# Ranking the last pair of tiles inside the block loop, and splitting the block weights while attention drains

## The chip, the cores and the metric

The kernel runs on one core of one Trainium2 chip. The metric is the device time of one execution in microseconds (us). A core has TensorE (PE, with its weight loads PEld), VectorE (DVE), ScalarE (ACT), GpSimd (POOL) and SyncE (SP), which here only issues transfers.

## What is computed

Two layers over 2048 rows of 256 numbers, each an attention and an expert layer, all in float32. The change concerns the end of the second layer:

```python
x = x + _L1_xattn_ref(_layernorm(x), ctx_2048, ...)          # 16 heads, 4 kv heads, rope, softmax
x = x + _L1_ffn_ref(_layernorm(x), gate_w, w_gate, w_up, w_down)

def _L1_ffn_ref(...):            # H=256, F=176, 8 experts, top 2
    logits = x @ gate_w
    topw, sel = top_k(softmax(logits), 2); topw = topw / topw.sum()
    y_e = (silu(x @ w_gate[e]) * (x @ w_up[e])) @ w_down[e]
    out = sum over the two chosen experts of topw * y_e
```

## The kernel before

The 2048 rows are 16 tiles of 128 rows, which stay in on-chip memory as `x_all`. The second attention (`second_attention`) works in 64 steps, four per tile, eight per pair of tiles (`BODY1` = 8). `Turns` runs a function `step(i, j)` on every engine: three pairs unrolled, then a loop, then the last pair and a drain of some more steps unrolled. A step does work of several ages: it projects step u, scores step u−4, turns the probabilities of u−5, multiplies the values of u−6 and projects the output of u−7 (L1641 to L1698). So attention itself is through at step 70, seven after the last projection.

After a pair's output the same steps rank its rows for the experts, with lags counted from the pair's first step: moments at 12 and 15, aggregation at 16, normalisation and TensorE's turn at 17, the gate's logits at 18, ranking at 19, choosing and TensorE's counting at 20, placing and GpSimd's scatter into the DRAM tensor `picked_rows` at 21. The rows go to eight experts' regions in blocks of 128. Tiles 0 to 11 are one group with their own blocks, tiles 12 to 15 another; `count_blocks` and `place_blocks` (15 small VectorE operations) turn a group's totals into each block's expert and first row. The last pair's lags end at step 77, so the drain is 14 steps:

```python
turn = Turns(BODY1, STEPS1, 14, 3)
...
turn.run(act, step)                      # then the weights
for n, (whole, high, _) in enumerate(weights.pieces): ...
    nc.scalar.copy(high, whole).then_inc(weights_high, 1)
```

The expert weights are loaded by SyncE when the last projections are through (they take the place of the attention's weights). TensorE multiplies in a reduced format, so every number is split in a high part and a low rest. The four pieces of the weights (two of 128x2816 for gate and up, two of 88x2048 for down) are copied by ScalarE (L1884, high) and subtracted by VectorE (three pieces, L2089) or GpSimd (one, L1608) after the 78 steps. Counting the first group's blocks is at step 74.

The attention is one program block: no engine begins the second expert layer (`second_ffn`) before all have left it. There, 46 blocks run: SyncE loads 128 rows (L1396), TensorE turns them (L2193), multiplies gate and up (L2213), turns the gated product (L2221) and multiplies down (L2231); ScalarE and VectorE copy, split and gate; SyncE stores the result over the rows (L2158). The first group's 31 blocks run first. GpSimd gathers each row's two results (L2183), VectorE adds them with their weights (L2308, L2311), and SyncE stores the tile (L2162). Group 1 is counted by VectorE in blocks 4 and 6, the two gate weights come from an exponent at block 8, and the first eleven output tiles are issued by SyncE inside its loop of loads and stores.

Each engine takes its instructions in the order written; semaphores alone hold engines to each other.

Of the kernel before, what the change touches and what calls it, by code (L numbers as in the profile page):

```python
# [1275 lines left out]
PARTS = 16640  # L1276


class Routes:
# [3 lines left out]
    def __init__(self, s, o_w):  # L1283
# [6 lines left out]
        self.ones = room[:, 3840:3904].bitcast(BF)  # L1290
        self.upto = room[:, 3904:3968].bitcast(BF)
        self.earlier = room[:, 3968:4032].rearrange("p (e f) -> p e f", e=E1)
        self.job = room[:, 4032:4032 + GROUP_JOBS[0]]
        self.step = room[:, 4064:4064 + FIRST_TILES]
# [3 lines left out]
        self.log_var = s.sb("b_log_variance", [P, 2, 1])  # L1298
        self.rstd = s.sb("b_rstd", [P, 2, 1])
        self.place0 = room[:, 1280:1296].rearrange("p (a e) -> p a e", a=2)  # L1300
        self.logits = room[:, 1296:1312].rearrange("p (a e) -> p a e", a=2)
        self.rank = room[:, 1312:1328].rearrange("p (a e) -> p a e", a=2)
        self.hot = room[:, 1328:1360].rearrange("p (a n e) -> p a n e", a=2, n=2)
        self.best_of = room[:, 1360:1392].rearrange("p (a n e) -> p a n e", a=2, n=2)
# [5 lines left out]
        self.where = room[:, 1392:1408].rearrange("p (a e) -> p a e", a=2)  # L1310
        self.slot_of = room[:, 1408:1440].rearrange("p (a n e) -> p a n e", a=2, n=2)
        self.slot_f = room[:, 1440:1444].rearrange("p (a n) -> p a n", a=2)
# [5 lines left out]
        self.first_row = s.sb("b_first_row", [P, JOBS], I32)  # L1318


class BlockWeights:
# [3 lines left out]
    def __init__(self, whole, parts, high):  # L1325
        gu = lambda a: a.rearrange("p (e f) -> p e f", e=E1)
        n, m = E1 * 2 * HID1, E1 * D
        whole_gu = [gu(parts[:, k * n:(k + 1) * n]) for k in range(2)]
        high_gu = [gu(parts[:, 2 * n:3 * n]), gu(high[:])]
        d = [gu(parts[0:HALF1, 3 * n + k * m:3 * n + (k + 1) * m]) for k in range(4)]  # L1330
        self.gate_up = [high_gu, whole_gu]
        self.down = [d[2:4], d[0:2]]
        self.load_gate_up = [gu(whole[:, k * n:(k + 1) * n]) for k in range(2)]
        self.load_down = [gu(whole[0:HALF1, 3 * n + k * m:3 * n + (k + 1) * m]) for k in range(2)]
        piece = [*zip(self.load_gate_up + self.load_down, high_gu + d[2:4], whole_gu + d[0:2])]
        self.pieces = [piece[n] for n in (0, 2, 3, 1)]


POOL_PIECES1 = (1,)


def count_blocks(nc, dve, r, g, room, made_sem):

# [18 lines left out]
def place_blocks(nc, dve, r, g, room, made_sem):  # L1362

    cells = lambda lo, *shape: room[:, lo:lo + int(np.prod(shape))]
# [44 lines left out]
def second_attention(nc, ctx_in, rows, ctx_loaded, x_all, stats, mean_var, rstd, ident, q_parts, kv_parts, q_w, kv_w, o_parts, tables, mask,  # L1409
                     gate_w, routes, weights, picked, picked_zeroed, scattered, load_weights, gu_loaded, d_loaded, weights_low,  # L1410
                     block_rows, rows_ready, jobs_made, spent, live):
# [3 lines left out]
    with ExitStack() as ctx:  # L1415
# [60 lines left out]
        stats_done = s.sem("b_stats_done")  # L1476
        var_done = s.sem("b_var_done")
        log_var = s.sem("b_log_var")
        rstd_ready = s.sem("b_rstd_ready")
        picked_ready = s.sem("b_xn_ready")  # L1480
        picked_turned = s.sem("b_xn_turned")
        xnT_ready = s.sem("b_xnT_ready")
        logits_done = s.sem("b_logits_done")
        logits_kept = s.sem("b_logits_kept")
        ranking = s.sem("b_ranking")
        marking = s.sem("b_marking")
        marked = s.sem("b_marked")
# [40 lines left out]
        with nc.Block() as block:  # L1528

            @block.sync  # L1530
            def _(sp):
# [5 lines left out]
                for n in range(2):  # L1537
                    sp.wait_ge(projected[n], STEPS1)
# [947 lines left out]
```

## Time and profile before

| | |
|---|---|
| median of 3 runs | 1330.74 us (1329.98 to 1332.22) |
| profiled execution, own time | 1331.49 us |
| its span, first to last instruction | 1329.7 us |
| mean granted TensorE clock | 0.946 of full speed |
| busy share of the span | PE 88%, PEld 73%, DVE 67%, ACT 62%, POOL 57% |
| attention's last update of x | ends at 1160.40 us |
| second expert layer's first matmul (a transpose) | 1191.28 us |

A busy share is an average over stages. The stretch from 1160 to 1191 us is the one the change works in.

### The profile page before, as it was taken

The numbers are of one execution on the slowest core, as the hardware profiler recorded it, in microseconds if no ns is written. First come the engines' busy times: TensorE is split into PE (matmuls) and PEld (weight loads), VectorE is DVE, ScalarE is ACT, GpSimd is POOL, SyncE is SP. The second block draws the span as 40 slices with busy tenths as digits, with TensorE's granted clock in tenths as the row PEclk, the third lists the DMA queues.
The fourth block names the chain that finished last, engine by engine and source line by source line (L and its number), as shares of the span: only waits on it lengthen the run. The fifth ranks groups of instructions, "written<-read, shape, count | busy, mean of one in ns | idle before, by whom it ended". The sixth has DMA issues, their size and how long they took to land. (4 is left out here: it accounts for less than half of the span.)

```text
span 1329.7 us, 32401 instructions
## 1 busy us (share of the span) xinstructions
PE 1166.0 (88%) x9966; PEld 972.7 (73%) x9966; DVE 893.8 (67%) x2008; ACT 826.1 (62%) x2790; POOL 756.7 (57%) x672
## 2 busy tenths in 40 slices
PE   2999999999999759897079999999999999829993
PEld 2777777777777659675058999989898998718982
DVE  3777877777787556322856778778787878544454
ACT  0988888888889433233357666666666666435551
POOL 2788888888887141000655567675766667340045
PEclk9999999999999769899599999999999999959997
DMA  7912211211210314021200000000000000512355
GB/s 234 312 51 70 75 47 50 92 47 47 89 54 2 97 40 148 20 60 53 74 9 5 5 5 25 6 21 4 20 4 20 20 1 17 147 42 86 116 163 168
DMA packets 76175, 84.61 MB, mean 64 GB/s; under 512 B 7126, under 2 KB 71613, under 8 KB 75830
## 3 DMA queue, kind: packets, MB, share of 16 engines
q1 hardware_dynamic: 71478, 70.98, 17.0%
q0 software_dynamic: 4608, 12.52, 3.1%
q8 instruction: 46, 0.75, 0.3%
q14 instruction: 43, 0.35, 0.1%
HBM read 46.06 MB, written 37.49 MB: 63 GB/s over the span
## 5 line engine op out<-in xcount | busy, mean ns | idle before, releaser
L364 POOL TENSOR_TENSOR probs<-probs,rden 128x1024 f32<-128x1024 f32 x128 | 242.4, 1894 | 67.4 <-DVE rden L594 60.3
L527 ACT ACTIVATE probs<-ps_s,neg_max 128x256 f32<-128x256 f32 x512 | 240.3, 512 | 0.5 <-DVE neg_max L575 0.3
L1641 PE MATMUL a_ps_p<-second_parts,a_rowsT_high 128*128 128x512 f32 x512 | 174.4, 422 | 3.6 <-DVE a_sin L1915 2.1
L1569 POOL TENSOR_TENSOR a_cos<-a_cos,a_sin 128x512 f32<-128x512 f32 x96 | 124.7, 1299 | 69.1 <-DVE a_sin L1915 68.3
L575 DVE TENSOR_REDUCE neg_max<-ps_s 128x4 f32<-128x1024 f32 x128 | 155.4, 1214 | 5.0 <-PE ps_s L431 5.0
L1821 ACT ACTIVATE a_probs<-a_ps_s,a_neg_max 128x128 f32<-128x128 f32 x256 | 90.5, 366 | 109.3 <-DVE a_neg_max L1922 109.3
L431 PEld LDWEIGHTS ps_s<-ctx_split,q_split 64*128 64x128 f32 x1536 | 106.1, 190 | 49.1 <-issue 44.8
L462 PE MATMUL ps_o<-o_w,ctx_T 128*64 128x256 f32 x1024 | 138.8, 392 | 0.6 <-ACT heads L542 0.6
L431 PE MATMUL ps_s<-ctx_split,q_split 64*128 64x256 f32 x1536 | 135.1, 306 | 1.8 <-ACT probs L527 1.8
L527 ACT ACTIVATION_READ_ACCUMULATOR probs<-ps_s,neg_max 128x1 f32 x512 | 124.8, 244 | 0.0
L1579 POOL TENSOR_TENSOR a_probs<-a_probs,a_rden 128x512 f32<-128x512 f32 x64 | 66.8, 1043 | 91.9 <-DVE a_rden L1928 91.8
L1572 POOL TENSOR_TENSOR a_cos<-a_cos,a_inv_rms 128x512 f32<-128x512 f32 x96 | 100.5, 1047 | 7.5
L1641 PEld LDWEIGHTS a_ps_p<-second_parts,a_rowsT_high 128*128 128x128 f32 x512 | 89.0, 191 | 17.3 <-issue 2.9
L1641 PE MATMUL a_ps_p<-second_parts,a_rowsT_low 128*128 128x512 f32 x256 | 101.5, 396 | 0.0
L2183 POOL DMA_INDIRECT e_got<-picked_rows,b_slot x32 | 32.5, 1017 | 103.8 <-DMA picked_rows<-e_y 89.5
L462 PEld LDWEIGHTS ps_o<-o_w,ctx_T 128*64 128x64 f32 x1024 | 62.2, 136 | 35.2 <-ACT o_w L536 1.0
L582 DVE COPY o_w<-ps_pT 128x512 f32<-128x512 f32 x128 | 85.9, 671 | 1.8 <-PE ps_pT L448 1.8
L448 PE MATMUL ps_pT<-ident,probs 64*128 64x64 f32 x2048 | 85.7, 222 | 1.5 <-DVE o_w L582 1.5
L568 DVE TENSOR_TENSOR q_split<-ps_q,q_split 128x256 fp32r<-128x256 f32 x128 | 53.4, 417 | 49.1 <-ACT q_split L520 48.9
L536 ACT COPY o_w<-ps_pT 128x512 f32<-128x512 f32 x128 | 81.3, 635 | 3.8 <-PE ps_pT L448 3.8
L448 PEld LDWEIGHTS ps_pT<-ident,probs 64*128 64x128 f32 x2048 | 80.3, 139 | 3.1 <-issue 2.7
L1905 DVE TENSOR_REDUCE a_mean_sq<-a_square 128x4 f32<-128x512 f32 x96 | 65.4, 681 | 23.7 <-ACT a_square L1792 23.0
(313 smaller groups left out, 3153.8 us busy)
## 6 DMA issues: line engine op xcount, KB each, us to landing
picked_rows<-zero SPq DMA_DIRECT2D x16, 1152.0 KB, 5.1
a_rows<-picked_rows SPq DMA_DIRECT2D x46, 128.0 KB, 2.0
picked_rows<-e_y SPq DMA_DIRECT2D x46, 128.0 KB, 1.7
w<-L_ffn_W SPq DMA_DIRECT2D x4, 1408.0 KB, 11.8
ctx_twice<-ctx SPq DMA_DIRECT2D x32, 128.0 KB, 2.8
x_all<-x SPq DMA_DIRECT2D x4, 512.0 KB, 5.4
ctx_tile<-ctx SPq DMA_DIRECT2D x16, 128.0 KB, 2.1
w<-L_ffn_W SPq DMA_DIRECT2D x2, 1024.0 KB, 14.2
```

Source lines behind the costliest of these rows:

```text
L364: nc.gpsimd.tensor_tensor(p3, p3, rden[:, j % 4, :].unsqueeze(2).to_broadcast([P, 4, D]), ALU.mult).then_inc(probs_ready, 1)
L431: last = nc.tensor.matmul(ps_s[:, j % 2, 2 * r + qb, :], q_split[own, j % 4, qp, qb * P:(qb + 1) * P], ctx_split[own, k, b, cp, :], start= ...
L448: last = nc.tensor.transpose(ps_pT[:, half, 4 * r + 2 * kb + qb, :], probs[own, j % 4, 2 * r + qb, kb * P:(kb + 1) * P], ident[own, own])
L462: last = nc.tensor.matmul(ps_o[r * E0:(r + 1) * E0, :], ctx_T[:, k, kb, b * E0:(b + 1) * E0], probs_T[:, j % 2, r, kb, :], start=(kb == 0) ...
L527: last = nc.scalar.activation(probs[:, j % 4, c, :], ps_s[:, j % 2, c, :], ACT.Exp, bias=neg_max[:, j % 4, c:c + 1], scale=1.0, accum_out= ...
L536: nc.scalar.copy(halves_T[:, j % 2, 0], ps_pT[:, 0]).then_inc(turned_a, 1)
L575: nc.vector.tensor_reduce(neg_max[:, j % 4, :], ps_s[:, j % 2], AX.X, ALU.max, negate=True).then_inc(max_ready, 1)
L582: nc.vector.tensor_copy(halves_T[:, j % 2, 1], ps_pT[:, 1]).then_inc(turned_d, 1)
L1569: nc.gpsimd.tensor_tensor(turned_cos[:, n], turned_cos[:, n], turned_sin[:, n], ALU.add).then_inc(summed_up, 1)
L1572: nc.gpsimd.tensor_tensor(turned_cos[:, n], turned_cos[:, n], inv_rms[:, 2 * (j % 2) + n, :].unsqueeze(2).to_broadcast([P, HG, DH]), ALU.m ...
L1641: last = nc.tensor.matmul(ps_p[n][:], rowsT[r][:, k, source, c, :], weights[w][:, c, :], start=(m == 0), stop=(m == 5))
L1821: last = nc.scalar.activation(probs[:, m, a, :], ps_s[:, a, :], ACT.Exp, bias=neg_max[:, m, a:a + 1], scale=1.0, accum_out=den[:, m, a:a + 1])
```

## The change

The last pair of tiles (pair 7) leaves the attention's drain after its aggregation and deviation; its normalisation, turn, logits, ranking, choosing, counting and placing are called from the block loop of the expert layer, on the bank of `ps_y[0]`, and its scatter comes first on GpSimd there. For that the ranking functions move, unchanged, into a class `Ranking` (before: `Routes` and local functions). The drain is 7 steps. The weights' high and low parts are made in steps 65 to 68 and after; the weights lie in other regions so that they can be loaded two steps earlier. Counting the first group moves to steps 64 and 65, counting the second to blocks 15 and 17. SyncE issues all output tiles after its loop.

```diff
+    def keep_high(self, nc, n, done):        # pieces: gate/up 0, gate/up 1, down 0, down 1
+        whole, high, _ = self.pieces[n]
+        nc.scalar.copy(high, whole).then_inc(done, 1)
+    def keep_low(self, nc, eng, n, high_done, done):
+        whole, high, low = self.pieces[n]
+        eng.wait_ge(high_done, n + 1)
+        eng.tensor_tensor(low, whole, high, ALU.subtract).then_inc(done, 1)
...
# second_attention
-        turn = Turns(BODY1, STEPS1, 14, 3)
+        turn = Turns(BODY1, STEPS1, GROUPS + 3, 3)
# SyncE
-                    sp.wait_ge(projected[n], STEPS1)
+                    sp.wait_ge(projected[n], STEPS1 - 2)
                 load_weights(sp)
# GpSimd
+                    if at_step(i, j, 68):
+                        weights.keep_low(nc, nc.gpsimd, 2, weights_high, weights_low)
                 turn.run(pool, step)
-                for n in POOL_PIECES1: (one down piece)
+                weights.keep_low(nc, nc.gpsimd, 3, weights_high, weights_low)
# TensorE
-                    if at_step(i, j, 63):
+                    if at_step(i, j, 62):
                         add_up(0)
-                add_up(1)
# ScalarE
+                    if at_step(i, j, 65):
+                        act.wait_ge(gu_loaded, 64)
...
+                        weights.keep_high(nc, 0, weights_high)
+                    (steps 66, 67, 68: pieces 1, 2, 3)
                 turn.run(act, step)
-                (wait for the loads; four copies)
+                r.deviation(nc, act, TILES // 2 - 1)
# VectorE
-                    if at_step(i, j, 64):
-                        read_totals(0)
-                    if at_step(i, j, 74):
-                        count_blocks(...); place_blocks(...)
+                    if at_step(i, j, 63):
+                        r.read_totals(nc, dve, 0, ps_x)
+                    if at_step(i, j, 64):
+                        dve.wait_ge(r.totals_read, 1)
+                        count_blocks(...)
+                    if at_step(i, j, 65):
+                        place_blocks(...)
+                    if at_step(i, j, 68):
+                        weights.keep_low(nc, nc.vector, 0, weights_high, weights_low)
                 turn.run(dve, step)
-                read_totals(1)
-                (three pieces of the weights)
+                dve.wait_ge(x_updated, TILES)
+                r.take_moments(nc, x_all, TILES // 2 - 1, 1)
+                dve.wait_ge(r.stats_done, TILES)
+                r.aggregate(nc)
+                weights.keep_low(nc, nc.vector, 1, weights_high, weights_low)
# second_ffn, SyncE
-                for n in range(JOBS + 8):
-                    if 4 <= n < JOBS:
+                for n in range(4, JOBS + 7):
+                    if n < JOBS:
                         load(n)
-                    if 0 <= n - 7 < JOBS:
+                    if n >= 7:
                         store(n - 7)
-                    if n - 6 in combine_at:
-                        store_tile(combine_at.index(n - 6))
-                for t in range(len(combine_at), TILES):
+                for t in range(TILES):
                     store_tile(t)
# GpSimd
+                pool.wait_ge(r.placed, last_pair + 1)
+                r.scatter(nc, last_pair, picked)
# TensorE, in down(n) before its matmuls
+                    if n == 2:
+                        pe.wait_ge(r.xnT_ready, last_pair + 1)
+                    (n == 4: logits_kept; n == 8: where_ready; n == 12: totals_read)
# TensorE, at the end of turn n
+                    if n == 3:
+                        pe.wait_ge(y_ready, 1)
+                        r.turn(nc, pe, last_pair, ps_y[0], ident)
+                    (n == 5: logits; n == 9: count; n == 13: add_up of group 1)
# ScalarE
-                    if n == 8:
+                    if n == 20:
                         (the exponent for the gate weights)
+                    if n == 3:
+                        r.copy_turned(nc, act, last_pair, ps_y[0])
# VectorE
-                (count_blocks at n == 4, place_blocks at 6, gate weights at 10)
+                (count_blocks at n == 15, place_blocks at 17, difference at 19, gate weights at 22)
+                    if n == 1:
+                        r.normalise(nc, dve, x_all, last_pair)
+                    (n == 5: keep_logits; 6: rank; 7: choose; 9: place; 13: read_totals)
```

## Rows read from the trace of the kernel before

**Rows 1.** Busy time by stretch: us, engines' busy us (instructions), PEclk, DMA share, GB/s

```profile
1160.40:1191.30 30.90, 3.42 (x16) 2.78 (x16) 16.10 (x43) 9.55 (x7) 16.54 (x7) 0.52 0.14 45
1200.00:1290.00 90.00, 87.82 (x606) 82.14 (x604) 43.03 (x138) 48.78 (x155) 9.46 (x10) 0.98 0.39 118
```

**Rows 2.** Timeline of TensorE: start, us, operation, idle time before and its releaser

```profile
1191.28 1.09 PE L2193 MATMUL e_ps_x<-ident,a_rows 128*128 128x128 f32 x4 [19.39 <-PEq L1528]
```

**Rows 3.** Timeline of VectorE after the attention's last output

```profile
1159.98 0.42 DVE L1946 TENSOR_TENSOR x_all<-x_all,a_ps_y 128x256 f32<-128x256 f32 x1 [1.78 <-PE a_ps_y L1698]
...
1164.43 0.25 DVE L1349 TENSOR_TENSOR a_square<-b_totals,o_w 128x96 f32<-128x96 f32 x1
...
1165.72 0.42 DVE L1373 TENSOR_TENSOR a_square<-a_square,o_w 128x248 f32<-128x248 f32 x1
...
1168.35 0.18 DVE L1390 CAST b_first_row<-a_square 128x31 int32<-128x31 f32 x1
...
1172.08 5.28 DVE L2089 TENSOR_TENSOR second_parts<-block_weights,second_parts 128x2816 fp32r<-128x2816 f32 x2
1177.29 3.08 DVE L2089 TENSOR_TENSOR second_parts<-block_weights,block_gate_up_high 128x2816 fp32r<-128x2816 f32 x1
```

**Rows 4.** Timeline of GpSimd in the same stretch: the last pair's scatter and a split

```profile
1172.37 3.64 POOL L1586 DMA_INDIRECT picked_rows<-o_w,b_slot_now  x1 [10.12 <-DVE b_slot_now L2022]
1176.32 4.90 POOL L1586 DMA_INDIRECT picked_rows<-o_w,b_slot_now  x1 [0.30 <-issue]
...
1183.78 4.51 POOL L1608 TENSOR_TENSOR second_parts<-block_weights,second_parts 88x2048 fp32r<-88x2048 f32 x1
```

**Rows 5.** Timelines of VectorE, ScalarE and GpSimd in the drain, steps 65 to 69

```profile
1139.27 0.69 DVE L1922 TENSOR_REDUCE a_neg_max<-a_ps_s 128x4 f32<-128x512 f32 x1 [1.50 <-PE a_ps_s L1667]
...
1143.45 0.69 DVE L1922 TENSOR_REDUCE a_neg_max<-a_ps_s 128x4 f32<-128x512 f32 x1 [0.74 <-PE a_ps_s L1667]
...
1149.62 0.37 ACT L1821 ACTIVATE a_probs<-a_ps_s,a_neg_max 128x128 f32<-128x128 f32 x1 [2.98 <-DVE a_neg_max L1922]
...
1151.00 0.60 ACT L1829 CAST a_heads_high<-a_ps_o 128x512 fp32r<-128x512 f32 x1
...
1154.04 0.17 DVE L1994 TENSOR_SCALAR b_mark<-o_w 128x16 bf16<-128x16 f32 x1
...
1156.43 0.16 DVE L2022 CAST b_slot_now<-o_w 128x4 int32<-128x4 f32 x1
...
1157.39 1.01 POOL L1586 DMA_INDIRECT picked_rows<-o_w,b_slot_now  x1 [4.76 <-DVE b_slot_now L2022]
```

**Rows 6.** Timeline of ScalarE: the four copies of the weights' high parts

```profile
1166.21 6.13 ACT L1884 CAST second_parts<-block_weights 128x2816 fp32r<-128x2816 f32 x3
1172.25 2.54 ACT L1884 CAST block_gate_up_high<-block_weights 128x2816 fp32r<-128x2816 f32 x1
```

**Rows 7.** Timelines of GpSimd and VectorE at step 60

```profile
1105.91 1.04 POOL L1572 TENSOR_TENSOR a_cos<-a_cos,a_inv_rms 128x512 f32<-128x512 f32 x1
...
1106.17 0.81 DVE L1994 TENSOR_SCALAR b_mark<-o_w 128x16 bf16<-128x16 f32 x1
```

**Rows 8.** Timeline of TensorE: a pair's turn and logits in the attention's loop

```profile
1087.21 0.60 PE L1712 MATMUL a_ps_x<-ident,o_w 128*128 128x128 f32 x4
...
1094.17 0.96 PE L1720 MATMUL a_ps_x<-gate_w,o_w 128*128 128x8 f32 x8
```

**Rows 9.** The end: timelines of the engines, one row of the chain

```profile
1289.65 0.60 SPq L2162 DMA_DIRECT2D out<-x_all  x1
...
1296.60 0.44 PE L2193 MATMUL e_ps_x<-ident,a_rows 128*128 128x128 f32 x2 [1.71 <-DMA a_rows<-picked_rows]
...
1308.59 0.37 ACT L2271 COPY e_y<-e_ps_y 128x256 f32<-128x256 f32 x1 [0.86 <-PE e_ps_y L2231]
...
1311.55 2.23 DMA picked_rows<-e_y
...
1314.56 1.00 POOL L2183 DMA_INDIRECT e_got<-picked_rows,b_slot  x1 [5.18 <-DVE x_all L2311]
```

More of the change, by code:

```diff
@@ new lines, in normalise @@
+    def normalise(self, nc, dve, x_all, p):
+        dve.wait_ge(self.rstd_ready, p + 1)
+        if isinstance(p, int) and 2 * (p - 1) >= FIRST_TILES:
+            dve.wait_ge(self.scattered[1], 64 * p - 32 * FIRST_TILES)
+        else:
+            wait(dve, self.scattered[0], 64 * p)
+        for a in range(2):
+            nc.vector.tensor_scalar(self.xn[:, a, :], x_all[:, 2 * p + a, :], self.mean_var[:, a, 0:1], self.rstd[:, a, :],
+                                    ALU.subtract, ALU.mult).then_inc(self.picked_ready, 1)
@@ new lines, in turn, with copy_turned @@
+    def turn(self, nc, pe, p, ps, ident):
+        pe.wait_ge(self.picked_ready, 2 * p + 2)
+        for a in range(2):
+            for c in range(2):
+                last = nc.tensor.transpose(ps[:, (2 * a + c) * P:(2 * a + c + 1) * P], self.xn[:, a, c * P:(c + 1) * P], ident[:])
+        last.then_inc(self.picked_turned, 1)
+    def copy_turned(self, nc, act, p, ps):
+        act.wait_ge(self.picked_turned, p + 1)
+        wait(act, self.logits_done, p)
+        nc.scalar.copy(self.xnT, ps[:]).then_inc(self.xnT_ready, 1)
@@ new lines, in logits, with keep_logits @@
+    def logits(self, nc, pe, p, ps, gate_w):
+        pe.wait_ge(self.xnT_ready, p + 1)
+        for a in range(2):
+            for c in range(2):
+                last = nc.tensor.matmul(ps[:, a * E1:(a + 1) * E1], self.xnT[:, (2 * a + c) * P:(2 * a + c + 1) * P],
+                                        gate_w[:, c, :], start=(c == 0), stop=(c == 1))
+        last.then_inc(self.logits_done, 1)
+    def keep_logits(self, nc, dve, p, ps):
+        dve.wait_ge(self.logits_done, p + 1)
+        nc.vector.tensor_copy(self.logits_of.rearrange("p a e -> p (a e)"), ps[:, 0:2 * E1]).then_inc(self.logits_kept, 1)
@@ new lines, in scatter, with add_up @@
+    def scatter(self, nc, p, picked):
+        for a in range(2):
+            for n in range(2):
+                nc.gpsimd.indirect_dma_start(out=picked, out_offset=bass.IndirectOffsetOnAxis(ap=self.slot_now[:, a, n:n + 1], axis=0),
+                                             in_=self.xn[:, a, :], in_offset=None,
+                                             bounds_check=PICKED - 1, oob_is_err=False).then_inc(self.scattered[group_of(p)], 16)
+    def add_up(self, nc, pe, g, ps):
+        pe.wait_ge(self.totals_kept, g + 1)
+        nc.tensor.matmul(ps[:, g * E1:(g + 1) * E1], self.ones, self.total[:, g, :], start=True,
+                         stop=True).then_inc(self.totals_done, 1)
@@ L1321, with read_totals, __init__ @@
+    def read_totals(self, nc, dve, g, ps):
+        dve.wait_ge(self.totals_done, g + 1)
+        nc.vector.tensor_copy(self.totals[:, g, :], ps[:, g * E1:(g + 1) * E1]).then_inc(self.totals_read, 1)
 class BlockWeights:
-    def __init__(self, whole, parts, high):
+    def __init__(self, whole, parts, o_w, down_low, down_high):
         gu = lambda a: a.rearrange("p (e f) -> p e f", e=E1)
[L1327 to L1336, printed above, removed]
```

439 lines of the change are left out of this document (214 added, 225 removed).

## The prediction

> **What bounds the kernel now.** I read the table by stretches first, then the order of instructions on each engine from the last attention steps to the start of the expert blocks, then the end of the chain of waits. The reader is to see that TensorE is the bound while the expert blocks run, and nothing is while attention drains into them.
>
> In the 90 us of steady blocks TensorE is busy for 87.8 us at a granted clock of 0.98 [rows 1]. Those 606 matmuls are 37.9 blocks of 16, so a block costs 2.37 us of TensorE, and beside it 43.03 / 37.9 = 1.14 us of VectorE and 48.78 / 37.9 = 1.29 us of ScalarE. In the 30.9 us before, TensorE works 3.4 us at 0.52 of full speed (the 1.2 GHz level); VectorE and GpSimd each work about half of it [rows 1].
>
> Who holds TensorE there? Its first transpose of a block waited 19.39 us for the end of the attention's program block (PEq L1528) and starts at 1191.28 [rows 2]. The last engine to finish that block is GpSimd: its weight split ends at 1183.78 + 4.51 = 1188.29 [rows 4], 2.99 us earlier; this hand-over, and the low clock at which the first blocks start, are no part of the change. Ahead of the split GpSimd scatters the last pair (from 1172.37), which needs the pair's slots, and VectorE makes those only after the first group's 15 counting operations, 1164.43 to 1168.53 [rows 3]. So a serial chain runs from the last update of x (1160.40) to 1188.29: normalise, count blocks, rank the last pair, scatter, split.
>
> **The change part by part.** Times are on the axis of the profile before.
>
> Steps up to 63 keep their work. The weight loads start two steps earlier, into a region the last two steps' projections no longer read; they only have to land before step 65 reads them, three steps on; what is late there would hold ScalarE's first copy, and the drain behind it, one for one.
>
> The five smaller counting operations move to step 64. They take 1165.72 − 1164.43 = 1.29 us [rows 3] and fall into the 1.50 us in which VectorE waited for the next scores [rows 5]: nothing. Were that idle time gone, they would cost 1.29 us. The other ten, 2.81 us (1165.72 to 1168.53), go into step 65, where only 0.74 us stood idle [rows 5]. The next row maximum comes 2.07 us late, and the latency chain of maximum, exponent, transpose and output with it: **+2.07 us** on the drain.
>
> ScalarE's four copies move into steps 65 to 68, after its other work. A gate/up piece is 2.54 us, a down piece (6.13 − 2.54) / 2 = 1.80 us [rows 6]. ScalarE waits 2.98 us for the maximum in that stretch [rows 5], and the maximum is now later still, so I cost these at nothing; without that cover each would push the exponents by its length.
>
> Step 68 is the dear one. GpSimd's first split (4.51 us) waits for the third ScalarE copy. That copy follows the heads' copy at 1151.00 (0.60 us long) [rows 5], so the split starts near 1151.60 + 1.80 = 1153.40. VectorE's marking, the first operation of `choose`, starts at 1154.04 in the same step [rows 5], 0.64 us behind; both shift by 2.07. A marking that meets a running GpSimd tensor operation waits for its end: 0.81 us, ending at 1106.98, beside a GpSimd operation ending at 1106.95 [rows 7], against 0.17 us alone [rows 5]. So the marking is held from 1156.11 to 1153.40 + 2.07 + 4.51 = 1159.98: **+3.87 us**. Queued behind it on VectorE are the moments, the heads' split and then the change's own gate/up split of 3.08 us [rows 3]; behind that stand `place` of pair 6 and the split of the last heads, for which the last output matmuls wait. VectorE ran these without a large gap, so the whole delay is 2.07 + 3.87 + 3.08 = 9.02 us. The last update ends at 1160.40 + 9.02 = 1169.4; with one or two microseconds of slack used it would be 1168.
>
> What comes after is short. Pair 6's slots are cast at 1156.43 + 0.16 + 9.02 = 1165.61; GpSimd follows 0.80 us later, as before (1156.59 to 1157.39 [rows 5]). Its four scatters, 1.01 us plus 0.30 us of issue [rows 4, 5], start at 1166.4, 1167.7, 1169.0 and 1170.3. VectorE takes moments of the last tile (some 0.7 us for statistics and aggregation, an estimate from its small operations of 0.2 to 0.4 us in rows 3) and starts its second gate/up split at 1170.1, to 1173.2. An indirect transfer that starts under such a split is held: 3.64 and 4.90 us instead of 1.01, the first ending 0.9 us after VectorE's first split, the second 0.9 us after its last [rows 3, 4]. So the fourth scatter ends at 1174.1, and GpSimd's last split at 1178.6. Block end moves from 1188.29 to 1178.6: **−9.7 us**.
>
> The Trainium skill, "SBUF — State Buffer", section "Who interferes with whom", describes this as an exclusive port pair that the first instruction keeps to its end, which speaks against putting splits on both engines at once; the marking's 0.81 us agrees. The same section infers that a two-input VectorE operation doesn't hold descriptor writing up; the 3.64 and 4.90 us here differ. By that inference the fourth scatter would end at 1171.6 and the last split, held by VectorE until 1173.2, at 1177.7, so the sum would be 0.9 us better; I go by the rows.
>
> In the block loop TensorE newly does pair 7's four transposes (0.60 us) and eight gate passes (0.96 us) at full clock [rows 8], with three tiny matmuls: **+1.6 us**, since it is the bound there. VectorE gets about 22 small operations, some 4.5 us by the 0.17 to 0.42 us of rows 3, over 13 blocks with 1.2 us free in each: hidden. The rank and the place, five and nine such operations with waits between, some 1.3 us each by estimate, come close to that room: tight but hardly crossed. ScalarE's extra copy is like the others of 128x512, about 0.6 us, against 1.08 us free. The group 1 counting moves from blocks 4 and 6 to 15 and 17, and the exponent with its function switch from block 8 to 20: same price, other place. GpSimd's scatter stands ahead of gathers that wait for block 30 anyway, and SyncE's first load of group 1 is at block 31, over ten blocks after the counting.
>
> At the end SyncE no longer issues output tiles between loads and stores. Before, an output issued at 1289.65 stood ahead of a load for which TensorE then waited 1.71 us [rows 9]: **−1.7 us**. The last y is ready at 1308.59 + 0.37 = 1308.96 but its store starts at 1311.55, with output issues ahead of it in SyncE's order [rows 9]. Between 0.60 us (one such issue) and 2.59 us (the gap) go; I take 1.8, as a store still needs its register load: **−1.8 us**. The gathers of the last four tiles start 0.78 us after that store lands (1313.78 to 1314.56) and GpSimd has been free since 1314.56 − 5.18 = 1309.38 [rows 9], so at most 4.9 us can be won here. Against it, all 16 outputs are now issued in a run after the last store. At 0.60 us each [rows 9], or twice that, the first twelve take 7 to 14 us, while the eight last gathers take 8 x 1.31 = 10.5 us of GpSimd beside them; at worst the outputs give the 3.5 us back.
>
> Sum: −9.7 + 1.6 − 3.5 = −11.6 us. The profiled execution took 1331.49 us for a span of 1329.7 (1.8 us lie around it); the median of the three runs shown is 1330.74, so the forecast is 1331.49 − 11.6 = 1319.9 beside its own time and 1319.1 beside the median; I give 1319.
>
> **Rivals.** (1) The splits do not hold each other up, because the order in step 68 falls the other way or the wait is shorter. Then slots come at 1156.59 + 2.07 + 3.08 = 1161.7, scatters end at 1167.7, the last split at 1172.2: −16.1 us in place of −9.7, and 1312.7. For it: the margin in step 68 is only 0.64 us. Against: VectorE's split and GpSimd's are both long and meet in any order, which alone keeps most of the delay.
>
> (2) The end gives nothing: output transfers in a burst share the transfer engines with the last gathers. That is 1319 + 3.5 = 1322.5. For it: beside gathers and outputs a load was already 1.71 us late [rows 9], so the transfer engines have no room to spare.
>
> (3) TensorE's clock falls in the longer gaps of steps 68 to 70 and the last outputs run at the 1.2 GHz level, or one stall of a few microseconds appears in the blocks: +2 to +4 us, 1321 to 1323. For it: TensorE waits some 3 us twice there, and it stood at 0.52 in the long gap [rows 1].
>
> (4) Slower: the last pair's steps stop TensorE in the blocks. Its stream meets the chain at the turn, the gate passes, the count and the totals, and four `down` steps wait as well. Decisive from 14 us in total, near 3.5 us at each of four places; with 4.5 us each it is 18, 1337. Against: each answer is asked for a block after it is made, and VectorE and ScalarE idle over 1 us per block [rows 1].
>
> **How the numbers follow.** Forecast 0.55, rival 1 0.14, rival 2 0.13, rival 3 0.14, rival 4 0.04. The likeliest case alone spans 1316 to 1322. The range takes in rivals 1 to 3: 1311 to 1325. A measurement here tells 0.2% (2.7 us) from no change; faster 0.94, within it 0.02, slower 0.04.
>
> **What would show it.** Right: attention's last update near 1168 to 1169, GpSimd's last split ending near 1178 and TensorE's first block transpose 3 us later; a marking of several microseconds in step 68; block time as before but for about 1.6 us around blocks 3 to 5; the last store issued within 1 us of the last y. Wrong: GpSimd's split overlapping VectorE's without delay; blocks 3 to 14 at 3 us or more each; last gathers landing in 4 us and more; any engine other than GpSimd ending the attention's block.

## The result, and the profile after

The changed kernel takes 1319.89 us (median of 4 runs, 1319.49 to 1320.12) against 1331.48 us for the kernel before (4 runs, 1329.98 to 1333.61) on the same chip: ratio 0.9911, 95% interval 0.9896 to 0.9926. The forecast was 1319 us in a range of 1311 to 1325. The profiled execution took 1319.49 us for a span of 1317.7.

First the busy time by stretch, to be held against [rows 1]: us, busy us of each engine (instructions), granted TensorE clock, DMA share, GB/s.

```profile
1140.00:1150.00 10.00, 8.45 (x66) 8.02 (x66) 7.62 (x25) 6.54 (x20) 1.04 (x1) 1.00 0.01 2
1150.00:1160.00 10.00, 9.03 (x56) 8.49 (x57) 6.58 (x15) 8.32 (x15) 3.74 (x3) 0.83 0.20 53
1160.00:1170.00 10.00, 6.33 (x27) 5.60 (x26) 8.51 (x15) 1.90 (x2) 3.89 (x2) 0.66 0.00 0
1171.40:1183.10 11.70, 0.00 (x0) 0.02 (x1) 3.64 (x4) 0.50 (x2) 8.74 (x3) 0.58 0.10 34
1192.00:1282.00 90.00, 87.40 (x619) 81.72 (x618) 46.04 (x158) 49.43 (x156) 13.14 (x14) 1.00 0.40 123
```

The stretch without attention's outputs, 30.9 us long before, is 11.7 us now; but the drain ahead of it works VectorE for 8.51 of 10 us, and TensorE's clock there is 0.83 and 0.66. The blocks look the same as before, at a clock of 1.00 (0.98 before).

Timelines of VectorE and GpSimd in the drain, which answer to [rows 3 to 5]:

```profile
1129.89 0.42 DVE L1357 BATCH_NORM_STATS2 b_stats<-x_all 128x6 f32<-128x256 f32 x1
...
1158.73 4.18 DVE L1425 TENSOR_SCALAR b_mark<-o_w 128x16 bf16<-128x16 f32 x1
...
1163.96 3.08 DVE L1509 TENSOR_TENSOR second_parts<-block_weights,second_parts 128x2816 fp32r<-128x2816 f32 x1
...
1167.76 0.16 DVE L1460 CAST b_slot_now<-o_w 128x4 int32<-128x4 f32 x1
...
1170.93 0.42 DVE L2041 TENSOR_TENSOR x_all<-x_all,a_ps_y 128x256 f32<-128x256 f32 x1 [2.35 <-PE a_ps_y L1833]
...
1172.01 3.06 DVE L1509 TENSOR_TENSOR second_parts<-block_weights,second_parts 128x2816 fp32r<-128x2816 f32 x1
```

```profile
1158.34 4.54 POOL L1509 TENSOR_TENSOR second_parts<-block_weights,second_parts 88x2048 fp32r<-88x2048 f32 x1 [1.02 <-ACT second_parts L1504]
1168.72 1.01 POOL L1471 DMA_INDIRECT picked_rows<-o_w,b_slot_now  x1 [5.84 <-DVE b_slot_now L1460]
...
1172.58 3.34 POOL L1471 DMA_INDIRECT picked_rows<-o_w,b_slot_now  x1 [0.30 <-issue]
1175.93 4.52 POOL L1509 TENSOR_TENSOR block_down_low<-o_w,block_down_high 88x2048 fp32r<-88x2048 f32 x1
```

And TensorE's first transpose of a block, which answers to [rows 2]:

```profile
1183.11 1.08 PE L2207 MATMUL e_ps_x<-ident,a_rows 128*128 128x128 f32 x4 [12.22 <-PEq L1673]
```

The marking (L1425) lasts 4.18 us and ends with GpSimd's split. The fourth scatter lasts 3.34 us and ends 0.85 us after VectorE's second split. GpSimd ends the program block at 1180.45, TensorE starts 2.66 us later.

To compare two executions, their start has to be taken off. I take as the mark the statistics of pair 6's second tile, in step 63 (L1357 above, 1129.89). The weights' loads and one small sum of TensorE have moved ahead of it, but the two row maxima before it lie at the same distance from it in all 13 profiles of this study (8.71 to 8.72 and 1.20 us), so nothing of the change shows there. In the kernel before, and in e1 below, which differs from it only in SyncE's last orders, it is:

```profile
1127.77 0.41 DVE L1950 BATCH_NORM_STATS2 b_stats<-x_all 128x6 f32<-128x256 f32 x1
```

```profile
1130.07 0.42 DVE L1950 BATCH_NORM_STATS2 b_stats<-x_all 128x6 f32<-128x256 f32 x1
```

So e1, the same program up to there, is 2.30 us late as well (at 670 us, in the first attention step, the two already lie 2.18 us apart, the changed kernel 2.08); over the 13 profiles the row lies between 1126.36 and 1130.09. The 2.12 us of the changed kernel there are thus no work of the change. From this row on ("us from the mark"):

| | before | after | difference | forecast |
|---|---|---|---|---|
| last update of x ends | 32.63 | 41.46 | +8.83 | +9.02 |
| last GpSimd split ends | 60.52 | 50.56 | −9.96 | −9.7 |
| first transpose of a block | 63.51 | 53.22 | −10.29 | −9.7 |
| from it to the first product of block 38 | 93.49 | 93.50 | +0.01 | +1.6 |
| from there to the last y | 24.19 | 21.75 | −2.44 | −1.7 |
| from the last y to the end of the span | 20.74 | 19.34 | −1.40 | −1.8 |

With the 2.12 us ahead of the mark this is −12.0 us, which are the two profiled times, 1331.49 and 1319.49. Without them the trace gives −14.1, the medians −11.6 with an interval of −9.9 to −13.8 (0.9926 and 0.9896 of 1331.48).

The end, which answers to [rows 9]: ScalarE's last y, a chain row of its store and GpSimd's first gather behind it.

```profile
1297.99 0.37 ACT L2305 COPY e_y<-e_ps_y 128x256 f32<-128x256 f32 x1 [1.36 <-PE e_ps_y L2253]
...
1299.48 1.91 DMA picked_rows<-e_y
...
1302.16 1.00 POOL L2197 DMA_INDIRECT e_got<-picked_rows,b_slot  x1 [0.85 <-DMA picked_rows<-e_y]
```

The gather starts 3.80 us after the last y (1298.36), against 5.60 before.

### The profile page after: what moved, and what is told of

It reads as the page before. It is cut to its first block and busy times, and to the rows that moved or that the text cites. A ratio compares the mean times of both kernels' runs of the same rounds, so it can differ in the third digit from the quotient of the medians.

```text
span 1317.7 us, 32407 instructions
## 1 busy us (share of the span) xinstructions
PE 1165.8 (88%) x9966; PEld 973.3 (74%) x9966; DVE 895.9 (68%) x2007; ACT 826.1 (63%) x2790; POOL 757.7 (58%) x673
## 5 line engine op out<-in xcount | busy, mean ns | idle before, releaser
L406 PE MATMUL ps_q<-x_split,score_w 128*128 128x256 f32 x256 | 66.2, 341 | 13.5 <-DVE q_split L568 6.4
## 6 DMA issues: line engine op xcount, KB each, us to landing
w<-L_ffn_W SPq DMA_DIRECT2D x4, 1408.0 KB, 11.7
w<-L_ffn_W SPq DMA_DIRECT2D x2, 1024.0 KB, 14.1
```

## The experiments

Theory: the gain is the last pair's chain, taken out of the drain, and SyncE's order at the end; splitting the weights in the drain gives next to nothing, since VectorE and GpSimd exclude each other and only the sum of their splits counts. Main rival: the splits in the drain are the gain. All ratios are to the kernel before on the same chip.

| run | median us | ratio | interval |
|---|---|---|---|
| e1 outputs last, rest as before | 1328.92 | 0.9984 | 0.9972 to 0.9996 |
| e2 changed, outputs between | 1322.91 | 0.9936 | 0.9922 to 0.9949 |
| e3 changed, rank in the drain | 1332.97 | 1.0012 | 1.0000 to 1.0023 |
| e4 changed, splits at the end | 1318.51 | 0.9904 | 0.9888 to 0.9920 |
| e5 changed, again | 1321.24 | 0.9925 | 0.9900 to 0.9951 |
| e6 changed, GpSimd's splits late | 1320.21 | 0.9922 | 0.9896 to 0.9949 |
| e7 changed, splits on VectorE | 1313.26 | 0.9865 | 0.9841 to 0.9890 |
| e8 e7 + gap + scatter in blocks | 1310.20 | 0.9834 | 0.9807 to 0.9861 |
| e9 e7 + a last GpSimd memset | 1313.57 | 0.9852 | 0.9835 to 0.9868 |
| e10 e8 + down splits in blocks | 1305.86 | 0.9799 | 0.9783 to 0.9816 |
| e11 changed, placing in step 66 | 1318.95 | 0.9898 | 0.9882 to 0.9915 |

**e1 and e2: the end alone, and all but the end.** The edit of e1 on the kernel before; e2 is its reverse on the changed one.

```diff
-                for n in range(JOBS + 8):
-                    if 4 <= n < JOBS:
+                for n in range(4, JOBS + 7):
+                    if n < JOBS:
                         load(n)
-                    if 0 <= n - 7 < JOBS:
+                    if n >= 7:
                         store(n - 7)
-                    if n - 6 in combine_at:
-                        store_tile(combine_at.index(n - 6))
-                for t in range(len(combine_at), TILES):
+                for t in range(TILES):
                     store_tile(t)
```

> The kernel before with one part of the change alone: SyncE issues all 16 output tiles after the last block's store. Theory (the tail's two terms of the prediction, 1.7 + 1.8 us): 3.5 us faster than the kernel before, ratio 0.9974; the load of a late block no longer holds TensorE for 1.7 us, and the last store is issued within 1 us of the last y. Rival (the end gives nothing, because 16 outputs in a row share the transfer engines with the last gathers): ratio between 0.999 and 1.001.

> The changed kernel with the outputs put back between loads and stores in SyncE's order. Theory (terms add up): 3.5 us slower than the changed kernel, 1323.4 us, ratio to the kernel before 0.994. Rival (the tail gives its part only together with the rest, or nothing): 1319.9 us, ratio 0.991. The second rival (the tail's loads cost more in the changed kernel because its blocks run closer together): 1325 us or more, ratio 0.995 or above.

e1 gains 2.4 us of the median, with an interval of 0.5 to 3.7, which still touches the rival's 0.999; in its trace the stretches from block 38 to the last y and from there to the end are 2.4 and 1.4 us shorter than before. e2 gives back 1.24 and 2.12 us in its trace, and its ratio is 0.0025 above the changed kernel's, 3.3 us, but only 0.0011 above that of e5, which is the same kernel again. A wait for a load stands in e2 again, as in [rows 9]:

```profile
1287.49 0.44 PE L2209 MATMUL e_ps_x<-ident,a_rows 128*128 128x128 f32 x2 [1.39 <-DMA a_rows<-picked_rows]
```

Both run the theory's way. What puts the rival without a gain out is the traces, more than the times: in the eleven profiles with the new order the first stretch takes 21.0 to 22.3 us and the second 19.2 to 20.1, in the two with the old one 24.2 and 23.0, and 20.7 and 21.4.

**e3: the last pair back in the drain.** In place of the steps in the expert blocks, behind the attention's steps on VectorE (the other engines alike):

```diff
                 r.aggregate(nc)
+                r.normalise(nc, dve, x_all, TILES // 2 - 1)
+                r.keep_logits(nc, dve, TILES // 2 - 1, ps_x)
+                r.rank(nc, dve, TILES // 2 - 1)
+                r.choose(nc, dve, TILES // 2 - 1)
+                r.place(nc, dve, TILES // 2 - 1, ps_x)
+                r.read_totals(nc, dve, 1, ps_x)
                 weights.keep_low(nc, nc.vector, 1, weights_high, weights_low)
```

> The changed kernel with the last pair's normalising, turn, gate passes, ranking, placing, scatter and totals put back behind the attention's steps; the weight splits stay in the drain. Theory (the gain comes from taking this chain out of the drain): pair 7 can be normalised only when pair 6's scatters have landed, near 1176 us of the trace, and then needs some 3.5 us of turn, copy and gate passes, 2 us of ranking, 2 us of placing and four scatters of 1.3 us; GpSimd ends the attention's program block near 1194 instead of 1180.5, and 1.6 us come back in the expert blocks: 12 us slower than the changed kernel, 1332 us, ratio to before 1.000. Rival (the gain comes from splitting weights in the drain): at most 4 us slower than the changed kernel, 1324 us, ratio 0.9945.

Its median is 13.1 us above the changed kernel's; the theory said 12. Its timelines, GpSimd first:

```profile
1171.58 4.51 POOL L1509 TENSOR_TENSOR block_down_low<-o_w,block_down_high 88x2048 fp32r<-88x2048 f32 x1
1184.33 3.66 POOL L1471 DMA_INDIRECT picked_rows<-o_w,b_slot_now  x1 [8.24 <-DVE b_slot_now L1460]
...
1190.85 0.97 POOL L1471 DMA_INDIRECT picked_rows<-o_w,b_slot_now  x1 [0.30 <-issue]
```

```profile
1173.09 3.48 DVE L1378 TENSOR_SCALAR o_w<-x_all,b_mean_var,b_rstd 128x256 f32<-128x256 f32 x2 [3.57 <-DMA picked_rows<-o_w,b_slot_now]
...
1184.04 3.08 DVE L1509 TENSOR_TENSOR second_parts<-block_weights,second_parts 128x2816 fp32r<-128x2816 f32 x1
```

The normalising waits for pair 6's scatter, is then held to the end of GpSimd's split (1176.09), and the next scatter is held behind VectorE's split: the program block ends at 63.33 us from the mark, 12.8 later than in the changed kernel. With the splits in the drain and the new order at the end, but without the new place of the last pair, the kernel is no faster than before. The earlier counting stays in e3 as well; no run prices its new place by itself.

**e4: the splits back at the end, the last pair in the blocks.** All `keep_high` and `keep_low` are issued behind the steps.

> The changed kernel with all four weight splits, ScalarE's copies too, put back behind the attention's steps; the last pair stays in the expert blocks. Theory (VectorE and GpSimd hold each other up, so the 2 x 3.08 and 2 x 4.51 us of splits take about 15 us in sum wherever they stand): the last update of x comes 7 us earlier, near 1164 us of the trace, but GpSimd's last split ends within 1.5 us of the changed kernel's 1180.5; time 1318.4 to 1321.4 us, ratio to before 0.990 to 0.9925. Rival (the drain hides the splits of step 68): 3.08 + 4.51 us come back at the end, 1327.5 us, ratio 0.997.

```profile
1156.72 0.16 DVE L1425 TENSOR_SCALAR b_mark<-o_w 128x16 bf16<-128x16 f32 x1
...
1162.66 0.42 DVE L2034 TENSOR_TENSOR x_all<-x_all,a_ps_y 128x256 f32<-128x256 f32 x1 [1.78 <-PE a_ps_y L1832]
...
1166.72 3.08 DVE L1509 TENSOR_TENSOR second_parts<-block_weights,second_parts 128x2816 fp32r<-128x2816 f32 x1
```

```profile
1163.94 3.71 POOL L1471 DMA_INDIRECT picked_rows<-o_w,b_slot_now  x1 [0.30 <-issue]
1167.67 6.49 POOL L1509 TENSOR_TENSOR second_parts<-block_weights,second_parts 88x2048 fp32r<-88x2048 f32 x1
1174.12 4.49 POOL L1509 TENSOR_TENSOR block_down_low<-o_w,block_down_high 88x2048 fp32r<-88x2048 f32 x1
```

The marking is 0.16 us again, the last update ends at 36.72 us from the mark instead of 41.46. But GpSimd's first split is stretched to 6.49 us, since VectorE's second still runs until 1169.80 when it starts, and the program block ends at 52.25, 1.7 us later than in the changed kernel (1.5 at most were expected). In time the two are not to be told apart. So the drain hides under 2 us of 15, and the rival's 7.6 us are out. The last update came 4.7 us earlier, not the 7 that were expected; part of what is missing is TensorE's clock, which fell in e4's drain too: its row maximum of step 67 starts 24.74 us from the mark, against 23.43 in the changed kernel.

**e5: the changed kernel again.**

> The changed kernel unchanged, to have its time and its profile beside the next three. Its profile lay 2.1 us behind the kernel before already ahead of the changed region; a run of the kernel before's own order of work lay as far behind, so the theory is that this varies from run to run: the time is 1318 to 1321.5 us, and the profile may lie anywhere within 2.5 us there. Rival (the changed kernel's layout costs 2.1 us ahead of the region): the same 2.1 us again.

The mark lies at 1129.02, the last update ends 41.45 us from it and the block 50.54: within 0.02 us of the first profile. Ahead of the mark the offset varies, as e1 showed. From the mark on, these two profiles agree, but the drain doesn't repeat in every execution: e2 and e3 run the same code up to the last update, and end it at 40.28 and 40.29 us, 1.2 earlier (see the drain below).

**e6 and e7: no GpSimd split in the drain; no GpSimd split at all.**

```diff
-                    if at_step(i, j, 68):
-                        weights.keep_low(nc, nc.gpsimd, 2, weights_high, weights_low)
...
                 turn.run(pool, step)
-                weights.keep_low(nc, nc.gpsimd, 3, weights_high, weights_low)
...
                 weights.keep_low(nc, nc.vector, 1, weights_high, weights_low)
+                weights.keep_low(nc, nc.vector, 2, weights_high, weights_low)
+                weights.keep_low(nc, nc.vector, 3, weights_high, weights_low)
```

This is e7; e6 keeps both on GpSimd, behind the steps.

> The changed kernel with GpSimd's first weight split moved from step 68 to behind the steps. Theory (GpSimd's split holds VectorE's marking): the marking takes 0.17 us instead of 4.18, the last update of x comes 4 us earlier, the scatters too; then GpSimd's two splits of 4.5 us stand in a row behind the fourth scatter, which the second VectorE split holds, and the program block ends about 1 us later than in the changed kernel: 1320 to 1321.5 us, ratio 0.992. Rival (the marking is held by something else, such as the new place of the counting): the marking still takes 4 us and the end is 4.5 us later, 1324 us, ratio 0.995.

> The changed kernel with GpSimd's two splits given to VectorE, behind its others; GpSimd splits nothing. By the rate of VectorE's own split, 3.08 us for 2816 columns, one of 2048 columns is 2.24 us there, against 4.51 on GpSimd. Theory (the two engines exclude each other, so only the sum counts, 10.6 us instead of 15.2): the marking takes 0.17 us, the last update comes 4 us earlier, VectorE's last split ends near 1176.5 on the changed kernel's axis instead of GpSimd's 1180.5: 4 us faster than the changed kernel, 1316 us, ratio 0.988. Rival (the engines share the splits, so two on GpSimd are work that VectorE is spared): the end is no earlier or up to 4.5 us later, 1320 to 1324.4 us, ratio 0.991 to 0.995.

In e6 the marking takes 0.17 us and the last update ends at 37.03 us from the mark, 4.4 earlier; the block ends at 50.57, to 0.01 us where it was:

```profile
1157.67 0.17 DVE L1425 TENSOR_SCALAR b_mark<-o_w 128x16 bf16<-128x16 f32 x1
...
1174.96 4.50 POOL L1509 TENSOR_TENSOR block_down_low<-o_w,block_down_high 88x2048 fp32r<-88x2048 f32 x1
```

What GpSimd's early split wins for itself, it takes from VectorE. In e7 the same piece costs half:

```profile
1170.92 2.28 DVE L1509 TENSOR_TENSOR second_parts<-block_weights,second_parts 88x2048 fp32r<-88x2048 f32 x1
1173.12 2.28 DVE L1509 TENSOR_TENSOR block_down_low<-o_w,block_down_high 88x2048 fp32r<-88x2048 f32 x1
```

```profile
1175.73 1.09 PE L2206 MATMUL e_ps_x<-ident,a_rows 128*128 128x128 f32 x4 [8.90 <-PEq L1673]
```

2.28 us against 4.52 for a down piece. The block ends at 47.36 us from the mark, 3.2 us earlier, and TensorE starts 0.33 us behind it, not 2.66: 5.5 us in all. The last update came only 2.2 us earlier, at 39.24, where 4 were expected, because TensorE's clock fell on the way (see e9). The median is 8.0 us below e5's, the profiled span 6.9 (1310.4 to 1317.3), of which 1.0 lies ahead of the mark. The Trainium skill, "GPSIMD Engine Reference", section "Engine selection", puts elementwise work of two inputs on VectorE, GpSimd being about half as fast; the trace agrees (2.28 to 4.52). The kernel before had one of the two down pieces on VectorE already (5.28 us for two splits in [rows 3]); the change moved it to GpSimd.

**e8: what the drain can still hide.** On e7: the first split to the end of step 69, `place_blocks` of group 0 to step 66, pair 6's scatter to the head of GpSimd's expert blocks, and pair 7's steps there four blocks later.

> All four splits on VectorE, the first of them in the gap in which VectorE waits for the last output (end of step 69); the ten placing operations of group 0 in step 66 instead of 65, where VectorE waits some 3 us for the gate logits and the next scores; pair 6's scatter moved into the expert blocks as well, and pair 7's steps there four blocks later, so that no GpSimd work is left behind the attention's steps. Theory: from the run without splits in the drain, less 2.07 us for the placing, the last update ends near 1165.7 on the changed kernel's axis, and three splits of 3.08 + 2.24 + 2.24 us behind the moments end at 1174: 6.3 us faster than the changed kernel, 1312 to 1315.5 us, ratio 0.9865. Rival (the scatter and the later steps cost the blocks what the drain wins, or the block end is set by something else): 1318 us or more, ratio 0.990 or above.

The block ends at 44.72 us from the mark (5.8 before the changed kernel's, 6.3 were expected), the first transpose comes at 45.05, and the median is 11.0 us below e5's. The rival is out. The time lies 1.8 us under the expected range, which had left out the shorter hand-over.

```profile
1175.10 1.09 PE L2207 MATMUL e_ps_x<-ident,a_rows 128*128 128x128 f32 x4 [10.02 <-PEq L1673]
```

**e9: is it GpSimd's being last?** On e7:

```diff
                 turn.run(pool, step)
+                pool.wait_ge(weights_low, 4)
+                nc.gpsimd.memset(eps[:], RMS_EPS)
```

> The kernel with all splits on VectorE, and one more GpSimd operation behind the steps: a memset of one element per partition that waits for the last split. In the runs so far TensorE's first transpose of the expert blocks came 2.7 to 3.1 us after the end where GpSimd's weight split was last, and 0.33 us where VectorE's was. Theory (the hand-over is slow when GpSimd is the last engine to finish the attention's program block, whatever it did): about 2.5 us between the end of the memset and the first transpose, 2.5 us slower than without it, 1316 us, ratio 0.9885. Rival (the long GpSimd split itself takes that time beyond its recorded end): 0.5 us slower at most, 1313.8 us, ratio 0.987.

```profile
1174.96 0.10 POOL L1742 MEMSET rms_eps<- 128x1 f32 x1 [3.62 <-DVE block_down_low L1509]
```

```profile
1177.70 1.09 PE L2208 MATMUL e_ps_x<-ident,a_rows 128*128 128x128 f32 x4 [11.38 <-PEq L1673]
```

A memset of 0.10 us, and the hand-over is 2.64 us again, 2.80 from VectorE's end: the theory, by the trace. (All these count from GpSimd's recorded end; whether it is done by then, no row shows.) The times don't show the 2.5 us: the ratio is 0.9852, on another chip than e7's 0.9865, and the median of 1313.57 us is the rival's 1313.8 rather than the theory's 1316. So the hand-over is shown in the trace and its worth in the median is not. For the two profiled executions the traces say why: TensorE's clock fell in e7's drain and not in e9's, at the same gate passes behind the same wait.

```profile
1149.11 1.88 PE L1397 MATMUL a_ps_x<-gate_w,o_w 128*128 128x8 f32 x8 [2.51 <-ACT o_w L1391]
1150.84 2.05 PE L1794 MATMUL a_ps_s<-kv_w,q_w 128*128 128x128 f32 x8
```

```profile
1151.17 1.06 PE L1397 MATMUL a_ps_x<-gate_w,o_w 128*128 128x8 f32 x8 [2.52 <-ACT o_w L1391]
1152.09 1.14 PE L1796 MATMUL a_ps_s<-kv_w,q_w 128*128 128x128 f32 x8
```

The gate passes took 0.96 us at full clock in [rows 8]: 1.88 and 2.05 are the lower level, 1.06 and 1.14 nearly the upper one throughout. e9's last update ends at 36.69 us from the mark, e7's at 39.24, and their first transposes come at 47.6 and 47.7.

**e10: down splits where the blocks wait anyway.**

```diff
                 for n in range(2):
                     part_rows(n)
+                keep_low(2)
...
                         part_rows(n + 2)
+                    if n == 0:
+                        keep_low(3)
```

TensorE waits for two splits ahead of the blocks and for all four ahead of its first `down`.

> The kernel with the splits on VectorE, the gap used and pair 6's scatter in the expert blocks, and in addition the two splits of the down weights moved into the start of the expert blocks, one behind the first two row splits and one ahead of the first gating, since only the first down product needs them. VectorE idled 3.3 us at the first place and 1.2 us at the second there, against 2.28 us each. Theory (VectorE's last split is the end of the attention's program block): the first transpose comes 4.5 us earlier, 1.1 us of it goes back at the second place; 3.4 us faster than without it, 1306.8 us, ratio 0.981. Rival (the first blocks are bound elsewhere, or ScalarE's or SyncE's part of the hand-over is next): less than 1 us faster, 1309 us or more, ratio 0.983.

The fastest kernel of the study: the first transpose comes at 39.18 us from the mark, 5.9 before e8's, and the ratio is 0.0035 lower, 4.7 us, where 3.4 were expected.

```profile
1168.96 1.09 PE L2205 MATMUL e_ps_x<-ident,a_rows 128*128 128x128 f32 x4 [5.63 <-PEq L1673]
```

Of the 5.9 us, 1.5 are there at the last update already (35.14 against 36.60 us from the mark), though both run the same code up to it: in the 6 us from 27 us behind the mark TensorE's clock was 1.00 in e10 and 0.74 in e8. The other 4.4 are the two splits, 4.5 by the expectation.

**e11: the placing in step 66**, one number changed in the diff.

> The changed kernel with the ten placing operations of group 0 in step 66 instead of 65, where VectorE waits for the gate logits and the next scores. Theory (the prediction's term of 2.07 us): the row maximum of step 66 and all that follows it come 2 us earlier, the marking is still held some 4 us since GpSimd's split comes earlier as well, and GpSimd's last split ends 2 us earlier: 1318.2 us, ratio 0.990. Rival (the holding absorbs it, since GpSimd's split doesn't move): the marking is held for 6 us and the end is the same, 1320.3 us, ratio 0.9918.

```profile
1144.10 0.69 DVE L2017 TENSOR_REDUCE a_neg_max<-a_ps_s 128x4 f32<-128x512 f32 x1 [0.74 <-PE a_ps_s L1802]
...
1150.74 0.68 DVE L2017 TENSOR_REDUCE a_neg_max<-a_ps_s 128x4 f32<-128x512 f32 x1
...
1155.88 4.00 DVE L1425 TENSOR_SCALAR b_mark<-o_w 128x16 bf16<-128x16 f32 x1
```

The row maximum of step 66 starts 15.88 us from the mark against 17.85 in the changed kernel (1144.10 and 1147.74), 1.97 earlier: this is the term of 2.07 us. But the ten operations now stand right ahead of the row maximum of step 67, which follows them without a wait and comes only 0.91 us earlier (22.52 against 23.43; against e2's and e3's 23.28 it is 0.76). The marking is still held for 4.00 us. The last update ends at 39.53 and the block at 48.63, each 1.93 earlier than in the changed kernel's profile, as the theory has it; but in e2, with the placing where the changed kernel has it, they end at 40.28 and 49.38, so that 0.75 us of the 1.93 are left when TensorE's clock is less in the way. The new place thus gives about 0.8 us of the 2, and the rest goes with the clock. The ratio of 0.9898 beside e5's 0.9925 agrees in direction and is not told apart from it.

## Why the prediction was right, point by point

- **The bound.** The chain from the last update to GpSimd's last split set TensorE's start, and the last pair was its dear part: e3 puts it back and loses 13.1 us.
- **The placing, +2.07.** 1.97 at the row maximum of step 66, by e11. Two steps on, at the marking, it is 2.17 between the kernel before and e2 (26.27 and 28.44 us from the mark), the counting in step 64 included, which was forecast at nothing. The 1.93 at e11's end is no proof of it, as said there.
- **The marking, +3.87.** The row is 4.18 us against 0.17 alone; without GpSimd's split (e6) it is 0.17 and the last update 4.4 us earlier. GpSimd's split started 0.39 us ahead of it, where 0.64 were forecast: the order that rival 1 doubted held in every profile with the split there (after, e2, e3, e5, e11), by 0.39 to 0.59 us.
- **The drain, +9.02, and the block end, −9.7.** Measured +8.83 and −9.96, in e5 again. That the first is so near is in part luck. In e2 and e3 the last update ends at +7.65. The placing (2.17) and the marking (3.99 less 0.17 us in e2) cost there what was forecast; with the split's 3.08 they make 9.07, so that 1.4 us of it must have gone into waits that were there anyway. This is the slack that the prediction allowed with its second figure, 1168: on the axis of the profile before, e2's last update ends at 1168.05. The other 1.2 us of the changed kernel's profile go with TensorE's clock. In the same two stretches behind the mark in which it was 0.83 and 0.66 above, it was in e2:

```profile
1149.68:1159.68 10.00, 7.84 (x57) 7.22 (x57) 6.89 (x15) 8.60 (x15) 4.34 (x3) 1.00 0.17 53
1159.68:1169.68 10.00, 6.00 (x30) 5.20 (x30) 8.16 (x16) 1.50 (x2) 3.86 (x3) 0.83 0.03 12
```

```profile
1169.43 0.42 DVE L2041 TENSOR_TENSOR x_all<-x_all,a_ps_y 128x256 f32<-128x256 f32 x1 [1.77 <-PE a_ps_y L1833]
```

- **The fourth scatter** was held by VectorE's second split as forecast, to 0.85 us after its end. The Trainium skill, "SBUF — State Buffer", section "Who interferes with whom", infers that a two-input VectorE operation leaves descriptor writing alone; for these indirect transfers, 3.34 us here and 3.66 in e3, where the other scatters of the same loops took 0.97 to 1.01, say otherwise.
- **Rival 1 and the free copies.** Mutual holding was there, so rival 1 falls. That ScalarE's copies cost nothing was not tested by itself; the 2.17 us at the marking, which the counting and the placing make up, leave no room for the copies ahead of it.
- **The blocks, +1.6.** This is where the forecast failed, in the words "same price, other place" for the exponent's function switch. The pair's steps cost what was said: from block 2 to block 7 the changed kernel takes 12.98 us, before 11.43, +1.55; from the first transpose to block 14 it takes 36.88 us, and e3, which has the switch at the same block but none of the steps, 35.11, +1.8. But three blocks behind the switch take 9.95 us before (block 9 to 12) and 8.66 after (21 to 24). The place alone doesn't make that difference: e2, with the switch where the changed kernel has it, takes 10.02. TensorE's clock goes with it, as these stretches of e2 and of the changed kernel right behind the switch show:

```profile
1239.00:1244.00 5.00, 5.00 (x30) 4.84 (x28) 1.04 (x4) 1.59 (x5) 0.00 (x0) 0.70 0.29 89
```

```profile
1240.00:1245.00 5.00, 4.94 (x38) 4.68 (x38) 2.07 (x9) 2.44 (x8) 0.00 (x0) 1.00 0.36 112
```

- Why the clock falls behind the switch in one execution and not in the other stays open. With the switch at block 20 six of nine profiles have the short form (8.6 to 8.7 us: after, e4 to e7, e11) and three the long one (9.9 to 10.0: e2, e3, e9); with it at block 24 both (e8, e10) have the short one, 8.5 and 8.6, and with it at block 8 both (before, e1) the long one, 9.95 and 10.00. So a later place may have made the fall rarer, which would be a gain of the change of up to 1.3 us; two profiles with the old place are too few to show it.
- The 2.37 us that the prediction gives a block "of TensorE" are the stretch of 90 us divided by 37.9 blocks; TensorE's busy time is 87.82 / 37.9 = 2.32. Nothing in the sum rests on it.
- **The tail, −1.7 and −1.8.** Measured −2.44 and −1.40, sum −3.8 against −3.5; e1 and e2 show that it stands by itself, so rival 2 falls. The last store starts 1.12 us after the last y (1299.48), a little over the 1 us that the prediction gave as a sign; before it was 2.59. In the first part more than the one wait of 1.71 us is gone; which loads were late besides was not taken apart.
- **Rival 3, the clock in the drain,** came in part: 0.83 and 0.66 in the stretches above, in e5's as well. It is contained in the +8.83, with about 1.2 us by e2 and e3; e7 beside e9 gives a larger one, 2.5 us.
- **The sum.** −11.6 forecast, −11.6 between the medians, −14.1 from the mark. That the first two agree to the decimal is luck: the profile of before began its drain early (1127.77), in the last update 1.2 us of the clock stand where slack would have been, and the blocks gave 1.6 us more than forecast.

What the prediction did not see is that the change spent part of its own gain: it moved a down piece from the engine that does it in 2.28 us to the one that needs 4.52, both prices in [rows 3, 4], and left GpSimd to end the program block.

## What to carry to other kernels

Where VectorE and GpSimd hold each other up, splitting elementwise work between them saved nothing here (e6): add up what both have to do, and give it to the faster one (e7, e8). A chain that runs before a hand-over can be moved behind it where its answers are needed many blocks later, as the second group's were here; and work that only a later step of the first block needs may follow it there too (e10). Before two traces are subtracted, line them up at the last row that the change can't have touched: up to 3.7 us lay ahead of it here. And look at TensorE's clock before a difference is put down to an edit: between executions of the same code it moved the drain's end by 1.2 to 2.5 us.

## What was not expected of the hardware

- The program block's end takes 2.64 to 3.1 us to reach TensorE when GpSimd is the last engine (2.99 before, 2.66 after, 3.08 in e3, 2.64 in e9 behind a memset of 0.10 us), and 0.33 us when VectorE is (e7, e8, e10).
- A GpSimd split of 88 x 2048 that started under a VectorE split took 6.49 us instead of 4.5 (e4): where they wait for each other, the wait is counted into the row of the one that waits.
- TensorE's clock fell in the same 2.5 us wait in one execution and not in another (e7, e9), at 2.5 us of time; behind the same function switch it fell in three of nine profiles, at 1.3 us.
